# LayerNorm finished per token tile through a diagonal matmul, and the first expert's gates run per token tile

## The diff under test

- The xbeta bank and the tile x2 go. beta (a one-hot matmul) and x (an identity matmul) are accumulated already transposed, in the bank of x2T of each tile.
- The LayerNorm is finished there by a third matmul, of `centered` (tokens x features) with diag(rstd), which gives the scaled and transposed tile. VectorE makes diag as identity times rstd. The two transposes go.
- On VectorE statistics, moments and var_eps go tile by tile, then centered and diag tile by tile; GpSimd makes two powers of one column each in place of one of two columns.
- ScalarE copies x2T and then x2T_hi of tile 0, then of tile 1.
- The gates of g = 0 and 1 run per tile with 128 columns each, around the second normalizing matmul; the up projections still wait for both tiles.
- The filler behind the front stage is 6 matmuls instead of 14.

```diff
-    WARM, FILL = 26, 14
+    WARM, FILL = 26, 6
-        x2T_ps = [down_ps, up_ps[0]]
+        x2T_ps = [down_ps, spare_ps]
 # GpSimd
-            pool.wait_ge(s_var, 1)
-            nc.gpsimd.tensor_tensor(rstd[:, :], var_eps[:, :], neg_half[:, :], ALU.pow).then_inc(s_rstd, 1)
+            for t in range(TT):
+                pool.wait_ge(s_var, t + 1)
+                nc.gpsimd.tensor_tensor(rstd[:, t:t + 1], var_eps[:, t:t + 1], neg_half[:, t:t + 1], ALU.pow).then_inc(s_rstd, 1)
 # ScalarE
             for t in range(TT):
                 act.wait_ge(s_x2T_ps, t + 1)
                 nc.scalar.activation(x2T[:, t * P:(t + 1) * P], x2T_ps[t][:, 0:P], ACT.Copy).then_inc(s_x2T, 1)
-            for t in range(TT):
                 nc.scalar.activation(x2T_hi[:, t * P:(t + 1) * P], x2T_ps[t][:, 0:P], ACT.Copy).then_inc(s_x2hi, 1)
 # VectorE
             for t in range(TT):
                 dve.wait_ge(s_y, t + 1)
                 nc.vector.bn_stats(stats[:, t, :], y_ps[t][:, 0:D]).then_inc(s_stats, 1)
-            for t in range(TT):
                 dve.wait_ge(s_stats, t + 1)
                 nc.vector.bn_aggr(moments[:, t, :], stats[:, t, :]).then_inc(s_moments, 1)
-            dve.wait_ge(s_moments, TT)
-            nc.vector.tensor_scalar(var_eps[:, :], moments[:, :, 1], LN_EPS, None, ALU.add).then_inc(s_var, 1)
+                dve.wait_ge(s_moments, t + 1)
+                nc.vector.tensor_scalar(var_eps[:, t:t + 1], moments[:, t, 1:2], LN_EPS, None, ALU.add).then_inc(s_var, 1)
...
             for t in range(TT):
                 nc.vector.scalar_tensor_tensor(out=centered[:, t, :], in0=y_ps[t][:, 0:D], scalar=moments[:, t, 0:1],
                                                in1=gamma_tok[:, t, :], op0=ALU.subtract, op1=ALU.mult).then_inc(s_centered, 1)
-            dve.wait_ge(s_centered, TT)
-            dve.wait_ge(s_xbeta, 1)
-            dve.wait_ge(s_rstd, 1)
-            for t in range(TT):
-                nc.vector.scalar_tensor_tensor(out=x2[:, t, :], in0=centered[:, t, :], scalar=rstd[:, t:t + 1],
-                                               in1=xbeta_ps[:, t * D:(t + 1) * D], op0=ALU.mult, op1=ALU.add).then_inc(s_x2, 1)
+                dve.wait_ge(s_rstd, t + 1)
+                nc.vector.tensor_scalar(diag[:, t, :], ident[:, :], rstd[:, t:t + 1], None, ALU.mult).then_inc(s_diag, 1)
 # TensorE
-                out = xbeta_ps[:, t * D:(t + 1) * D]
-                nc.tensor.matmul(out, onehot[:, tok], tables_in[:, 0, :], start=True, stop=False)
-                mm = nc.tensor.matmul(out, x_in[:, tok], ident[:, :], start=False, stop=True)
-            mm.then_inc(s_xbeta, 1)
+                nc.tensor.matmul(x2T_ps[t][:, 0:P], tables_in[:, 0, :], onehot[:, tok], start=True, stop=False)
+                nc.tensor.matmul(x2T_ps[t][:, 0:P], ident[:, :], x_in[:, tok], start=False, stop=False)
...
-            pe.wait_ge(s_relu, KA)
-            for t in range(TT):
-                pe.wait_ge(s_x2, t + 1)
-                nc.tensor.transpose(x2T_ps[t][:, 0:P], x2[:, t, :], ident[:, :]).then_inc(s_x2T_ps, 1)
+            def normalized(t):
+                pe.wait_ge(s_centered, t + 1)
+                pe.wait_ge(s_diag, t + 1)
+                nc.tensor.matmul(x2T_ps[t][:, 0:P], centered[:, t, :], diag[:, t, :], start=False, stop=True).then_inc(s_x2T_ps, 1)
+            def first_gate(g, t):
+                for k in range(PAIR):
+                    f = slice((g * PAIR + k) * P, (g * PAIR + k + 1) * P)
+                    mm = nc.tensor.matmul(gate_ps[g][:, k * N + t * P:k * N + (t + 1) * P], gu_raw[:, 0, 0, f],
+                                          x2T[:, t * P:(t + 1) * P], start=True, stop=True)
+                if t == TT - 1:
+                    mm.then_inc(s_gate, 1)
...
             pe.wait_ge(s_gu[0], 16)
+            normalized(0)
+            pe.wait_ge(s_x2T, 1)
+            pe.wait_ge(s_relu, KA)
+            first_gate(0, 0)
+            normalized(1)
+            first_gate(1, 0)
             pe.wait_ge(s_x2T, TT)
-            gate(0)
-            gate(1)
+            first_gate(0, 1)
+            first_gate(1, 1)
             pe.wait_ge(s_x2hi, TT)
             pe.wait_ge(s_xs, 1)
             up(0)
```

More of the change, by code:

```diff
@@ L88, in adapter_moe @@
         centered = sb("centered", [P, TT, D])
-        x2 = sb("x2", [P, TT, D])
+        diag = sb("diag", [P, TT, P])
         x2T = sb("x2T", [P, N])
@@ L112, in adapter_moe @@
         fill_ps = gate_ps[0]
-        xbeta_ps = spare_ps
-        x2T_ps = [down_ps, up_ps[0]]
+        x2T_ps = [down_ps, spare_ps]
         assert KA == len(hid_ps) and TT == len(y_ps)
@@ L137, in adapter_moe @@
         s_hid = sem("s_hid")
-        s_xbeta = sem("s_xbeta")
         s_y = sem("s_y")
@@ L144, in adapter_moe @@
         s_centered = sem("s_centered")
-        s_x2 = sem("s_x2")
+        s_diag = sem("s_diag")
         s_x2T_ps = sem("s_x2T_ps")
@@ L301, in _ @@
                 nc.vector.bn_stats(stats[:, t, :], y_ps[t][:, 0:D]).then_inc(s_stats, 1)
-            for t in range(TT):
                 dve.wait_ge(s_stats, t + 1)
                 nc.vector.bn_aggr(moments[:, t, :], stats[:, t, :]).then_inc(s_moments, 1)
-            dve.wait_ge(s_moments, TT)
-            nc.vector.tensor_scalar(var_eps[:, :], moments[:, :, 1], LN_EPS, None, ALU.add).then_inc(s_var, 1)
+                dve.wait_ge(s_moments, t + 1)
+                nc.vector.tensor_scalar(var_eps[:, t:t + 1], moments[:, t, 1:2], LN_EPS, None, ALU.add).then_inc(s_var, 1)
             dve.wait_ge(s_gamma, 1)
+            dve.wait_ge(s_ident, 1)
             for t in range(TT):
@@ L431, in gate @@
                     ps = gate_ps[g % NP][:, k * N:(k + 1) * N]
[L432 to L435, removed]
+                    mm = three(ps, gu_hi[:, e, 0, f], gu_lo[:, e, 0, f], x2T_hi[:, :], x2T_lo[:, :])
                 mm.then_inc(s_gate, 1)
```

## The computation

```python
h = relu(einsum('bsh,bha->bsa', x, W1[lang]) + b1[lang])
y = x + einsum('bsa,bah->bsh', h, W2[lang]) + b2[lang]
x2 = x + (y - mean(y)) * rsqrt(var(y) + 1e-5) * gamma[lang] + beta[lang]
out_e = (silu(x2 @ Wg[e]) * (x2 @ Wu[e])) @ Wd[e]          # also for the shared expert
result = x2 + (1 - sg) * sum_e gates[b, e] * out_e + sg * out_shared
```

## The kernel as it stood

| | |
|---|---|
| time, median of 3 runs (lowest to highest) | 60.32 us (60.14 to 60.38) |
| the profiled execution: its time; span of its slowest core | 60.37 us; 58.8 us |
| spans of the 8 cores | 57.4 to 58.8 us |
| mean granted TensorE clock | 0.995 on the slowest core, 1.000 on the others |
| busy: TensorE, its weight loads, VectorE, ScalarE, GpSimd | 54.5, 49.3, 34.5, 25.5, 1.8 us |
| chain that ended last, by engine | TensorE 92%, issue 1%, VectorE 1%, ScalarE 1% |

### Profiler output for the unedited kernel

The page is one execution under the profiler, slowest core; times in us unless marked ns, Lnnn a source line. Parts: engine busy times, 40 slices in busy tenths (PEclk is TensorE's granted clock), DMA queues, the critical chain, the costliest instruction groups (busy, mean ns, idle before and its releaser), DMA issues.

```text
span 58.8 us, 1185 instructions; the slowest of 8 cores (57.4 to 58.8 us)
## 1 busy us (share of the span) xinstructions
PE 54.5 (93%) x356; PEld 49.3 (84%) x356; DVE 34.5 (59%) x87; ACT 25.5 (43%) x52; POOL 1.8 (3%) x10
## 2 busy tenths in 40 slices
PE   2999999996999999999999999999999999999920
PEld 1666789984888999999999999999999999999800
DVE  1506047855499999578488398397397364041320
ACT  0450080205998662852943844745646503404000
POOL 4300000220000000000000000000000000000000
PEclk9999999999999999999999999999999999999998
DMA  0493999998999999997100000000000000000002
GB/s 0 99 308 61 287 305 316 318 319 266 397 277 337 323 304 320 329 312 281 46 1 11 0 0 0 0 0 0 0 0 0 11 0 0 0 0 0 6 0 89
DMA packets 3050, 7.83 MB, mean 133 GB/s; under 512 B 346, under 2 KB 612, under 8 KB 3044
## 3 DMA queue, kind: packets, MB, share of 16 engines
q1 hardware_dynamic: 3024, 7.74, 42.9%
q10 hardware_dynamic: 20, 0.01, 0.1%
HBM read 7.62 MB, written 0.13 MB: 132 GB/s over the span
## 4 chain that ended last, share of the span: by engine, by line
PE 92%; issue 1%; DVE 1%; ACT 1%; DVEq 0%; ACTq 0%
PE down_ps L458 26%; PE gate_ps L381 12%; PE up_ps L423 7%; PE gate_ps L423 6%; PE gate_ps L425 6%; PE up_ps L425 6%; PE gate_ps L424 6%; PE up_ps L424 6%; PE gate_ps L433 3%; PE up_ps L444 3%; PE gate_ps L387 2%; PE up_ps L396 1%; PE gate_ps L396 1%; PE spare_ps L411 1%; PE up_ps L404 1%
## 5 line engine op out<-in xcount | busy, mean ns | idle before, releaser
L333 DVE TENSOR_TENSOR h<-up_ps,silu 128x512 f32<-128x512 f32 (+1 forms) x18 | 12.1, 675 | 12.2 <-ACT silu L242 12.1
L242 ACT ACTIVATE silu<-gate_ps 128x512 f32<-128x512 f32 x18 | 10.7, 596 | 17.2 <-PE gate_ps L425 17.2
L458 PE MATMUL down_ps<-h,dn_raw 128*128 128x256 f32 x72 | 18.2, 379 | 0.0
L458 PEld LDWEIGHTS down_ps<-h,dn_raw 128*128 128x128 f32 x72 | 12.6, 190 | 1.0
L423 PE MATMUL gate_ps<-x2T_hi,gu_hi 128*128 128x256 f32 x32 | 12.0, 375 | 0.0
L329 DVE TENSOR_TENSOR gu_lo<-gu_raw,gu_hi 128x512 fp32r<-128x512 f32 x16 | 10.8, 682 | 0.8 <-ACT gu_hi L246 0.8
L246 ACT ACTIVATE gu_hi<-gu_raw 128x512 fp32r<-128x512 f32 x16 | 9.8, 621 | 0.0
L425 PE MATMUL gate_ps<-x2T_lo,gu_hi 128*128 128x256 f32 x32 | 9.0, 280 | 0.0
L424 PE MATMUL gate_ps<-x2T_hi,gu_lo 128*128 128x256 f32 x32 | 8.9, 279 | 0.0
L423 PE MATMUL up_ps<-xs_hi,gu_hi 128*128 128x256 f32 x31 | 8.8, 283 | 0.1
L425 PE MATMUL up_ps<-xs_lo,gu_hi 128*128 128x256 f32 x31 | 8.7, 282 | 0.0
(11 more groups left out here) (73 smaller groups left out, 39.5 us busy)
## 6 DMA issues: line engine op xcount, KB each, us to landing
gu_raw<-in_gate_up SPq DMA_DIRECT2D x9, 512.0 KB, 11.8
dn_raw<-in_down SPq DMA_DIRECT2D x9, 256.0 KB, 13.2
small_in<-in_small SPq DMA_DIRECT2D x1, 329.5 KB, 3.3
w_in<-in_w SPq DMA_DIRECT2D x1, 192.0 KB, 3.3
outT<-result SPq DMA_DIRECT2D x1, 128.0 KB, 1.7
tables_in<-in_tables ACTq DMA_DIRECT2D x1, 10.0 KB
```

Source lines behind the costliest of these rows:

```text
L242: nc.scalar.activation(silu[:, g % NP, :], gate_ps[g % NP][:, :], ACT.Silu).then_inc(s_silu, 1)
L333: nc.vector.tensor_tensor(h[:, g % NH, cols], up_bank(g, k)[:, cols], silu[:, g % NP, cols], ALU.mult).then_inc(s_h, 1)
L458: mm = nc.tensor.matmul(down_ps[:, 0:N], dn_raw[:, e, d], h[:, g % NH, k * N:(k + 1) * N], start=g == 0 and k == 0, stop=g == G - 1 and k ...
```

## Measured

The edit cost 1.7% of the run time.

The changed kernel takes 61.22 us (median of 4 runs, 61.01 to 61.31) against 60.23 us for the kernel before beside it (59.85 to 60.38). The ratio is 1.0169, 95% interval 1.0113 to 1.0224: slower by about 1.0 us. The profiled execution took 61.25 us, with a span of 59.7 us on its slowest core (58.2 to 59.7 us on the eight), and the granted clock was 1.000 on every core.

A forecast was written before the change was run, and what follows sets the result against it. The prediction took the end to go by expert 1's up weights, queued behind tile 1's x2T. Tile 1 0.8 us later, VectorE regaining 0.15, made those weights 0.65 later: 60.32 + 0.6 = 60.9 us, range 60.3 to 61.3 us.

The forecast's parts named there:

- The end goes by the time of tile 1, not by the gates: Expert 1's up-weight gu_lo, ahead of g = 2, ends a VectorE and ScalarE queue starting only at tile 1's x2T, 13.82 us.
- Tile 0 comes sooner: LayerNorm of tile 0: power ends near 11.85 us, diag at 12.25, normalizing matmul starts near 12.5, ScalarE copies 13.0 to 13.3.
- Tile 1 comes 0.8 us later: Tile 1's normalizing matmul, behind tile 0's gates, starts at 13.9 us; its copy runs 14.4 to 14.65, against 13.82 before.
- The gates and ups of expert 0 still end about 0.3 us sooner: On TensorE, expert 0's gate and up matmuls were to end about 0.3 us sooner despite the later tile 1.
- the product h of g = 0 no longer waits for the ups and VectorE gets back 0.15 us: On VectorE, h, starting at 16.90 us behind the ups before, would no longer wait, giving back perhaps 0.15 us.
- Behind expert 1's up matmuls TensorE has no slack: Up weights ready 0.65 us later; TensorE behind them cannot absorb it, so 0.6 us is added to the total.
- The way to the other side: Shorter per-tile chain, tile 1's copy ending near 13.6 us: all behind 0.3 us sooner, about 60.0 us; over 0.5% faster: 0.12.
- The total: Whole-kernel time: 60.32 + 0.6 = 60.9 us, range 60.3 to 61.3 us; chance of over 0.5% slower 0.65.

## Looking back

### Why the prediction held, and where its terms were off

The main cause: TensorE takes its matmuls in program order, and the change puts the matmul that completes tile 1 behind the first gates of tile 0, which must wait for ScalarE's copy of tile 0. The diagonal (diag) for tile 1's matmul was complete at 12.86 us, and the matmul loaded at 13.97 us. With that one matmul moved ahead of the gates and the rest of the change kept, it loaded 0.11 us after its diagonal, and the kernel took 0.9968 of the time of before (0.9940 to 0.9996), against 1.0169 (1.0113 to 1.0224) for the change as it is; each ratio was taken beside the kernel before, the first in a series at a granted clock of 0.94 to 0.97, the second at 1.00. "The MATMULs themselves stay in program order", says the Trainium skill in TensorE: Matmul & The Clock Gate, Part 2, "Step-by-step: what each phase is for", and lets only weight loads be pulled ahead; on the order of the matmuls the trace agrees, with 1.11 us between the end of tile 1's diag and the load of its matmul.

Point by point:

- The end goes by the time of tile 1, not by the gates: held. Expert 1's low part of the up weights (gu_lo) ended at 19.06 us instead of 18.19 us, TensorE idled 0.87 us ahead of the matmuls that use it instead of 0.26 us, and the last VectorE operation was 0.87 us later. With only that gu_lo moved ahead of the product h on VectorE, the ratio fell from 1.0169 to 1.0035 (0.9998 to 1.0071), while tile 1 was as late as ever. One more wait than forecast came in, 0.20 us of idle time on TensorE ahead of expert 1's first gates (17.65 us); it cost nothing, as the wait of 0.87 us behind it ended last.
- Tile 0 comes sooner: held nearly to the number. Its normalizing matmul was put near 12.5 us and started at 12.45 us; its copy was put at 13.0 to 13.3 us and ran from 13.01 to 13.29 us. A power of one column took 0.55 us instead of the 0.71 us of two, and it ended at 11.64 us where 11.85 us was forecast, but VectorE made the diagonal only behind tile 0's centered values, at 12.03 us, so nothing of that gain showed. That the later times still came out is in part luck: the step from the power to the diagonal was put shorter than it was.
- Tile 1 comes 0.8 us later, its copy ending by 14.65 us: the direction held, the size was short. It ended at 14.84 us, 1.02 us later. Two terms were too small. From tile 0's copy to the gates' load the prediction took 0.12 us from the trace of before; it was 0.24 us (13.29 to 13.53). And from the load of tile 0's gates to the start of tile 1's matmul the prediction counted 0.5 us, four passes and little more, where 0.55 us passed (13.53 to 14.08), four passes and the 0.11 us from that matmul's load to its start. Together with rounding they make the 0.19 us by which 14.65 us was short.
- The gates and ups of expert 0 still end about 0.3 us sooner: missed. The ups began at 15.95 us, against 15.77 us before, and took as long (1.89 us), so they were 0.2 us later. Their inputs hang on the same late copy of tile 1. The prediction drew from this step that the product h of g = 0 no longer waits for the ups and VectorE gets back 0.15 us. Measured from the start of the first LayerNorm statistics, tile 1's copy lost 1.08 us and expert 1's first up matmuls (g = 2) lost 0.94 us, so 0.14 us did come back, but by another way: VectorE's own work ahead of h had become later by more than the ups had. The term came out by luck.
- Behind expert 1's up matmuls TensorE has no slack: held. The 0.88 us lost at the load of these ups is 0.87 us at the last VectorE operation, and from the one to the other it is 37.88 to 37.89 us on every core before and after.
- The way to the other side, a per-tile chain so short that tile 1's copy ends near 13.6 us: not taken. Even with tile 1's matmul moved ahead of the gates, its copy starts 3.47 us after the first statistics, no sooner than the 3.40 us of before.
- The total: 0.6 us was forecast and 1.0 us measured. The trace accounts for 0.87 us at the last VectorE operation; of what that has over the forecast, 0.19 us is tile 1's copy, and the forecast had rounded its own 0.68 us (14.65 less 13.82, less 0.15) down to 0.6 us. The rest of the measured 1.0 us is inside the interval of the ratio, which is 0.7 to 1.35 us.

What of the change was neutral or good: with expert 0's gates over both tiles again and the new LayerNorm kept, the ratio was 1.0005 (0.9963 to 1.0046). The per-tile chain, with the filler of 6, brings tile 1's copy 3.47 us after the first statistics, the old chain 3.40 us: in this stage the new LayerNorm gains nothing. How it does with the filler of 14 and tile 1's matmul ahead was not measured. The shorter filler was a gain of 0.39 us up to the ups of g = 2: with 14 fillers put back in the changed kernel, they load 9.59 us after the first statistics instead of 9.20 us. That figure is of the stage; there is no ratio for it. With both gate pairs of tile 0 ahead of tile 1's matmul, in place of one, the same load comes another 0.45 us later, and the last VectorE operation comes 1.46 us later than with none ahead, at the same granted clock (0.953 and 0.954).

### What to carry to other kernels

On an engine that issues in order, work that finishes a tile goes ahead of work that only uses an earlier tile, above all if that use must first wait for another engine; the price is the wait plus the work, here 1.0 us for 0.44 us of matmuls. Before starting some work early, find the wait that ends last behind it: here gates per tile started the ups 0.39 us sooner, and 0.15 us was left at the next wait, for a tile that VectorE and ScalarE could only make from the last token tile on. A stage behind which the main engine is always busy gives every delay to the end undiminished, so the wait that ends last ahead of it can be read once and carried through: here 0.88 us at the load was 0.87 us at the end.

### What was not expected of the hardware

- TensorE behind its last wait kept its distances to 0.01 us on all eight cores: 37.88 to 37.89 us from the load for expert 1's ups to the last VectorE operation at a granted clock of 1.00, and 40.02 to 40.03 us on the slowest core of four other traces, with a clock of 0.950 to 0.954.
- A one-column power on GpSimd (128x1) took 0.55 us and a two-column one (128x2) 0.71 us, so split in two it costs 1.10 us in all. Here the second starts 0.23 us after the first ends, and that VectorE makes tile 1's centered values in the same time (until 12.66 us, the power until 12.42 us) keeps it off the path.
- The first load that waits for a copy of ScalarE came 0.22 to 0.25 us after the copy's recorded end in all traces with gates per tile (13.29 to 13.53 us in the changed kernel), and the next such load in the same stage 0.12 us after (14.84 to 14.96 us). Ahead of the first the program has a second wait behind that for the copy, for the relus, long met by then; ahead of the second it has none. In the kernel with expert 0's gates over both tiles the wait for the relus stands before that for the copies, and the load came 0.11 us after the copy (13.79 to 13.90 us). No run changed that wait alone, so the reason stays open.
